# Moving weight clipping, skip scalings and value projections around a state scan on eight cores

## What was changed

The skip scalings go from VectorE (at k = 3) to GpSimd, ahead of its masks. Cuts 2 and 3 and floor 1 of the UP weights leave the scan's table: cut 2 goes ahead of the product with z, cut 3 and the floor behind the shifts, and cut 1 of DOWN goes to a later group. GpSimd's two products per state are issued in halves of 512 elements, each with its own semaphore step. The value projections 0 and 1 go to state 14, behind sum 13, and the total of the DOWN weights ahead of the last sum. Three of the four remainders of k (`take_rest`) and `weigh_rows(1)` go behind the first copies or scans, and `move_dots` ahead of `move_reach(1)`.

```diff
--- before.py
+++ after.py
@@ -213,11 +213,10 @@
         spread_work(act_work, "sum", DOWN, (52, 55, 57, 59))
         spread_work(dve_work, "cut", GATE, (20, 22, 24, 26))
         spread_work(dve_work, "floor", GATE, (23, 27))
-        spread_work(dve_work, "cut", UP, (44, 46, 49, 52))
-        spread_work(dve_work, "floor", UP, (47, 53))
+        spread_work(dve_work, "cut", UP, (44, 46))
+        spread_work(dve_work, "floor", UP, (48,))
         for w in range(len(TOTAL_AT)):
             at(dve_work, ET * TOTAL_AT[w] + ET - 1, "scale", w, 0)
-        at(dve_work, 3, "skip", None, 0)
         at(dve_work, 4, "shift", None, 0)
 
         taken = 0
@@ -249,7 +248,7 @@
             return ps[:, DECAY_BANKS[k // 2 % len(DECAY_BANKS)], (k % 2) * SQ:(k % 2 + 1) * SQ]
 
         def spread(row):
-            return row.unsqueeze(1).broadcast_to([P, ET, SQ])
+            return row.unsqueeze(1).broadcast_to([P, 2, SQ])
 
         def rows_of(n, c):
             return bc_rows[:, n // BC_GROUP % 2, c, n % BC_GROUP, :]
@@ -334,13 +333,13 @@
             load(x, "x", x_loaded)
             sp.wait_ge(k_lo, T)
             load_piece(UP, 1)
-            sp.wait_ge(prod_done, BC_GROUP)
+            sp.wait_ge(prod_done, 2 * BC_GROUP)
             load_rows(2)
 
             for i in range(2):
                 sp.wait_ge(w_cut, FIRST_CHUNK[GATE] + PIECE * (i + 1))
                 load_piece(DOWN, i)
-            sp.wait_ge(prod_done, 2 * BC_GROUP)
+            sp.wait_ge(prod_done, 2 * 2 * BC_GROUP)
             load_rows(3)
             sp.wait_ge(w_cut, FIRST_CHUNK[UP] + PIECE)
             load(ctxT, "ctx_kv", values_loaded)
@@ -465,14 +464,14 @@
             def sum_states(n):
                 if n == 0:
                     pe.wait_ge(k_rest, 4)
-                if n < DS - 1:
-                    pe.wait_ge(prod_done, n + 1)
                 for e in range(0, ET, 2):
+                    if n < DS - 1:
+                        pe.wait_ge(prod_done, 2 * n + e // 2 + 1)
+                    else:
+                        pe.wait_ge(prod_last, e // 2 + 1)
                     for skipped in (e, e + 1):
                         if n == SKIP_AT[skipped]:
                             mm(y_sum(skipped), skip_diag[:, skipped, :], u[:, 1, skipped, :], start=False, stop=False)
-                    if n == DS - 1:
-                        pe.wait_ge(prod_last, e // 2 + 1)
                     pair = prod[:, n % 2, e:e + 2, :].rearrange("p i c -> p (i c)")
                     mm(ps[:, e // 2, :], ident, pair, start=n == 0, stop=n == DS - 1).then_inc(ysum, 1)
 
@@ -494,9 +493,9 @@
             last.then_inc(rowsT_ps, 1)
             pe.wait_ge(rowsT_ready, 2)
             dot_rows(0)
-            move_reach(1)
             pe.wait_ge(dots_ready, 1)
             move_dots()
+            move_reach(1)
             dot_rows(1)
             move_reach(2)
 
@@ -513,12 +512,15 @@
                     dot_rows(n + 2)
                 if n + 3 < DS:
                     move_reach(n + 3)
-
-            pe.wait_ge(values_loaded, 32)
-            project(VALUE_BANKS[0], ctxT, w_v, 2, 0, vproj)
-            project(VALUE_BANKS[1], ctxT, w_v, 2, 1, vproj)
+                if n == DS - 2:
+                    pe.wait_ge(values_loaded, 32)
+                    pe.wait_ge(weighed_done, DS)
+                    project(VALUE_BANKS[0], ctxT, w_v, 2, 0, vproj)
+                    project(VALUE_BANKS[1], ctxT, w_v, 2, 1, vproj)
+
+            pe.wait_ge(start_ready, DS)
+            total_weight(DOWN).then_inc(moved_back, 1)
             sum_states(DS - 1)
-            total_weight(DOWN).then_inc(moved_back, 1)
             for e in range(ET):
                 pe.wait_ge(yg_ready, e + 1)
                 for t in range(TQ):
@@ -1117,32 +1119,29 @@
                 dve.wait_ge(w_cut, FIRST_CHUNK[w] + min((i + 1) * PIECE, N_CHUNK[w]))
                 ts(piece, piece, -1.0, None, ALU.max).then_inc(w_floored, 1)
 
-            def scale_skip():
-
-                dve.wait_ge(ident_loaded, 16)
-                for e in range(ET):
-                    ts(skip_diag[:, e, :], ident, skip[:, e:e + 1], None, ALU.mult)
-
-            weight_work = {"scale": lambda w, _: scale_weight(w), "skip": lambda *_: scale_skip(), "shift": lambda *_: shift(0, 0, slice(0, T)), "cut": cut_chunk, "floor": floor_piece}
+            weight_work = {"scale": lambda w, _: scale_weight(w), "shift": lambda *_: shift(0, 0, slice(0, T)), "cut": cut_chunk, "floor": floor_piece}
 
             weigh_rows(0)
-            for i in range(4):
-                take_rest(k_parts, i, k_r1, 0, k_hi, k_rest)
+            take_rest(k_parts, 0, k_r1, 0, k_hi, k_rest)
             copy_dots(0)
+            take_rest(k_parts, 1, k_r1, 0, k_hi, k_rest)
             copy_starts(0)
-            weigh_rows(1)
             for n in range(DS):
                 for e in range(ET):
                     k = n * ET + e
                     dve.wait_ge(start_ready, n + 1)
-                    dve.wait_ge(dbu_done, n + 1)
+                    dve.wait_ge(dbu_done, 2 * n + e // 2 + 1)
                     dve.wait_ge(da_ready, 2 * (k // 2 + 1))
                     if n >= 2:
-                        dve.wait_ge(prod_done, n - 1)
+                        dve.wait_ge(prod_done, 2 * (n - 1))
                     v.tensor_tensor_scan(hs[:, n % 2, e, :], decay(k), dbu[:, n % 2, e, :], starts[:, n % 2, e:e + 1], ALU.mult, ALU.add).then_inc(scan_done, 1)
-                    if e == 0 and n + 1 < DS:
+                    if n == 0 and e < 2:
+                        take_rest(k_parts, 2 + e, k_r1, 0, k_hi, k_rest)
+                    if n == 0 and e == 1:
+                        weigh_rows(1)
+                    if e == (0 if n else 2) and n + 1 < DS:
                         copy_dots(n + 1)
-                    if e == 2 and n + 1 < DS:
+                    if e == (2 if n else 3) and n + 1 < DS:
                         copy_starts(n + 1)
                     for kind, w, c in dve_work.get(k, ()):
                         weight_work[kind](w, c)
@@ -1158,6 +1157,7 @@
             scale_weight(DOWN)
             ts(cw, wscale[:, DOWN:DOWN + 1], tg[:, 1:2], 1.0 / QB, ALU.mult, ALU.mult)
             ts(uw, wscale[:, UP:UP + 1], FWHT_NORM, None, ALU.mult)
+            cut_chunk(UP, 2)
             for e in range(ET):
                 dve.wait_ge(gate_z, e + 1)
                 dve.wait_ge(ysum, 2 * (DS - 1) + e // 2 + 1)
@@ -1173,8 +1173,9 @@
                 aggregate(t)
             for t in range(TQ):
                 shift(1 + t, 1, slice(t, t + 1))
+            cut_chunk(UP, 3)
+            floor_piece(UP, 1)
             cut_chunk(DOWN, 0)
-            cut_chunk(DOWN, 1)
             for t in range(TQ):
                 dve.wait_ge(xn_ready, t + 1)
                 ins = v.tensor_reduce(amax[:, t:t + 1], xn[:, t, :], AX.X, ALU.max, apply_absolute_value=True)
@@ -1186,7 +1187,7 @@
             for t in range(TQ):
                 quantise_rows(xn, xq, ascale, t, xq_ready)
             link(ts(aun, amaxc, uw, 1.0 / QB, ALU.mult, ALU.mult))
-            for c in range(2, N_CHUNK[DOWN]):
+            for c in range(1, N_CHUNK[DOWN]):
                 cut_chunk(DOWN, c)
             for i in range(N_CHUNK[DOWN] // PIECE):
                 floor_piece(DOWN, i)
@@ -1412,6 +1413,9 @@
                 add_rotated(i, k_ta, k_tb, k_rot, k_roped, k_added)
 
             pool.wait_ge(packed_loaded, 16)
+            pool.wait_ge(ident_loaded, 16)
+            for e in range(ET):
+                g.tensor_scalar(skip_diag[:, e, :], ident, skip[:, e:e + 1], None, ALU.mult)
             pool.wait_ge(xdbl_ready, 1)
             for e in range(ET):
                 g.tensor_scalar(u[:, 0, e, :], u[:, 0, e, :], seq_mask, None, ALU.mult).then_inc(masked, 1)
@@ -1432,14 +1436,16 @@
                 pool.wait_ge(landed, times)
                 if n >= 2:
                     pool.wait_ge(scan_done, ET * (n - 1))
-                g.tensor_tensor(dbu[:, n % 2], du[:, 1], spread(rows_of(n, 0)), ALU.mult).then_inc(dbu_done, 1)
+                for e in range(0, ET, 2):
+                    g.tensor_tensor(dbu[:, n % 2, e:e + 2], du[:, 1, e:e + 2], spread(rows_of(n, 0)), ALU.mult).then_inc(dbu_done, 1)
 
             def weigh_states(n):
 
-                pool.wait_ge(scan_done, ET * (n + 1))
                 if n >= 2:
                     pool.wait_ge(ysum, 2 * (n - 1))
-                g.tensor_tensor(prod[:, n % 2], hs[:, n % 2], spread(rows_of(n, 1)), ALU.mult).then_inc(prod_done, 1)
+                for e in range(0, ET, 2):
+                    pool.wait_ge(scan_done, ET * n + e + 2)
+                    g.tensor_tensor(prod[:, n % 2, e:e + 2], hs[:, n % 2, e:e + 2], spread(rows_of(n, 1)), ALU.mult).then_inc(prod_done, 1)
 
             pool.wait_ge(du_ready, 1)
             drive(0)
```

## The computation

```python
def _ssm_forward(hidden_states, z, ...):            # hidden_states = ctx, z = layernorm(x)
    x = jnp.einsum('ed,bld->bel', in_proj_w, hidden_states)
    u = jax.nn.silu(causal_conv(x, conv_w) + conv_b)
    x_dbl = jnp.einsum('ke,bel->bkl', x_proj_w, u)   # dt_lo, Bm (16 states), Cm (16 states)
    delta = jax.nn.softplus(jnp.einsum('er,brl->bel', dt_proj_w, dt_lo) + dt_proj_b)
    A = -jnp.exp(A_log)
    def step(state, xs):
        d_t, B_t, C_t, u_t = xs
        dA = jnp.exp(d_t[..., None] * A)
        state = state * dA + (d_t * u_t)[..., None] * B_t[:, None, :]
        return (state, jnp.einsum('ben,bn->be', state, C_t))
    y = scan(step) + D * u                           # D * u is the "skip"
    return swapaxes(y * jax.nn.silu(z), 1, 2)

def weight_quant(w):                                 # gate, up, down: 512 x 2048 each
    scale = 1.0 / jnp.clip(jnp.mean(jnp.abs(w)), EPS)
    return jnp.clip(jnp.round(w * scale), -1.0, 1.0) / scale

x = x + jnp.tanh(g_xattn[0]) * ssm(ctx, layernorm(x))
x = x + jnp.tanh(g_ffn[0]) * bitnet_ffn(layernorm(x))      # silu(gate) * up, Hadamard, down
x = x + jnp.tanh(g_xattn[1]) * cross_attention(layernorm(x), ctx)   # 32 heads of 16, rotary positions
x = x + jnp.tanh(g_ffn[1]) * ternary_linear(layernorm(x))
```

## The kernel as it stood

| what | value |
| --- | --- |
| median of 3 runs | 337.37 us (336.01 to 338.5) |
| the profiled execution's own time | 337.32 us |
| its span, slowest core (all cores 332.6 to 335.5) | 335.5 us |
| busy over the span: PE / DVE / ACT / POOL | 255.5 / 262.0 / 197.8 / 139.5 us |
| mean granted TensorE clock, core 6 | 0.883 |
| first scan starts, last product of the scan ends | 54.62 us, 157.92 us |
| chain that ended last, by engine | PE 42%, DVE 27%, issue 10%, POOL 9%, ACT 8% |

### Profiler output for the unedited kernel

The page is one execution under the profiler, slowest core; times in us unless marked ns, Lnnn a source line. Parts: engine busy times, 40 slices in busy tenths (PEclk is TensorE's granted clock), DMA queues, the critical chain, the costliest instruction groups (busy, mean ns, idle before and its releaser), DMA issues.

```text
span 335.5 us, 4603 instructions; the slowest of 8 cores (332.6 to 335.5 us)
## 1 busy us (share of the span) xinstructions
PE 255.5 (76%) x1630; PEld 137.8 (41%) x1630; DVE 262.0 (78%) x432; ACT 197.8 (59%) x304; POOL 139.5 (42%) x109
## 2 busy tenths in 40 slices
PE   5997535297555873839869946498887999999995
PEld 2442224244242442513429916453431444445441
DVE  0698789989899889997589899944569788875575
ACT  1685868897677999867593210272351477676411
POOL 0017673579765997665311976201041111111010
PEclk9789958589969898787998996969996799999999
DMA  7999586002997912200053430473322220000001
GB/s 176 312 334 313 153 153 196 0 0 61 236 210 206 270 24 67 60 1 0 2 156 63 74 63 1 145 124 49 123 43 50 52 49 1 4 1 15 3 2 63
DMA packets 14075, 32.32 MB, mean 96 GB/s; under 512 B 2946, under 2 KB 3938, under 8 KB 13026
## 3 DMA queue, kind: packets, MB, share of 16 engines
q1 hardware_dynamic: 13476, 31.92, 37.2%
q0 software_dynamic: 576, 0.10, 0.2%
HBM read 26.57 MB, written 0.56 MB: 81 GB/s over the span
## 4 chain that ended last, share of the span: by engine, by line
PE 42%; DVE 27%; issue 10%; POOL 9%; ACT 8%; DMA 2%; DVEq 0%; POOLq 0%; SPq 0%
PE ps L670 6%; PE ps L704 5%; PE ps L650 4%; PE ps L401 4%; POOL work L1435 3%; POOL rows_values L1442 3%; DVE shared L1142 3%; PE ps L418 3%; PE ps L397 3%; PE ps L477 2%; DVE work L1320 2%; PE ps L596 2%; DMA shared<-in_w_in 2%; ACT work L829 2%; DVE work L1085 2%
## 5 line engine op out<-in xcount | busy, mean ns | idle before, releaser
L1320 DVE TENSOR_REDUCE work<-ps 128x1 f32<-128x512 f32 x64 | 41.6, 685 | 10.3 <-PE ps L650 10.1
L1442 POOL TENSOR_TENSOR rows_values<-shared,down 128x1024 f32<-128x1024 f32 x15 | 38.2, 2550 | 24.7 <-DVE shared L1142 24.7
L1142 DVE TENSOR_TENSOR_SCAN shared<-ps,rows_values,work 128x256 f32<-128x256 f32 x64 | 45.6, 736 | 2.9 <-POOL work L1435 1.6
L954 ACT ACTIVATE work<-ps 128x1024 f32<-128x1024 f32 x32 | 32.7, 1023 | 19.4 <-PE ps L704 19.0
L457 PE MATMUL ps<-work,rows_t 128*32 128x128 f32 x256 | 12.5, 323 | 36.8 <-DVE work L1085 36.8
L1435 POOL TENSOR_TENSOR work<-work,down 128x1024 f32<-128x1024 f32 x16 | 39.8, 2491 | 1.2 <-DVE work L1075 1.2
L841 ACT ACTIVATE ps<-work,packed 128x256 f32<-128x256 f32 x64 | 29.2, 461 | 17.7 <-DVE shared L1142 15.2
L477 PE MATMUL ps<-rows_values,ident_ones 128*128 128x512 f32 x64 | 36.2, 689 | 3.1 <-POOL rows_values L1442 3.1
L829 ACT ACTIVATE work<-work,packed 128x256 f32<-128x256 f32 x64 | 31.3, 495 | 3.5 <-DVE work L1074 3.5
L397 PE MATMUL ps<-gate 128*128 128x512 bf16 x104 | 27.3, 420 | 4.5 <-ACT work L903 3.3
L769 ACT ACTIVATE work<-work,packed,wrec 128x2048 f32<-128x2048 f32 x13 | 26.9, 2083 | 5.6 <-DVE wrec L1107 5.6
(11 more groups left out here) (200 smaller groups left out, 524.4 us busy)
## 6 DMA issues: line engine op xcount, KB each, us to landing
work<-in_gate SPq DMA_DIRECT2D x2, 2048.0 KB, 19.5
work<-in_up SPq DMA_DIRECT2D x2, 2048.0 KB, 18.7
down<-rows_hbm SPq DMA_DIRECT2D x8, 512.0 KB, 9.8
work<-in_down SPq DMA_DIRECT2D x2, 2048.0 KB, 11.4
work<-work SPq DMA_DIRECT2D x48, 64.0 KB, 2.5
work<-work SPq DMA_DIRECT2D x46, 32.0 KB, 2.0
work<-in_ctx_kv SPq DMA_DIRECT2D x2, 512.0 KB, 6.6
work<-in_x_all SPq DMA_DIRECT2D x1, 1024.0 KB, 18.3
```

The source lines that it names most:

```text
L954: f(pt[:, unit % 4].rearrange("p j c -> p (j c)"), ps[:, 2 + 2 * (unit % 2):4 + 2 * (unit % 2), :].rearrange("p a c -> p (a c)"), ACT.Exp, ...
L1142: v.tensor_tensor_scan(hs[:, n % 2, e, :], decay(k), dbu[:, n % 2, e, :], starts[:, n % 2, e:e + 1], ALU.mult, ALU.add).then_inc(scan_done, 1)
L1320: v.tensor_reduce(mx[:, t, h:h + 1], ps[:, n_max % 2, :], AX.X, ALU.max).then_inc(max_done, 1)
L1442: g.tensor_tensor(prod[:, n % 2], hs[:, n % 2], spread(rows_of(n, 1)), ALU.mult).then_inc(prod_done, 1)
```

## Measured

Run time went down by 2.4%.

| | kernel before | changed kernel |
| --- | --- | --- |
| median, 4 runs each | 337.94 us (336.01 to 339.14) | 329.78 us (329.29 to 330.21) |
| ratio | | 0.9757, 95% interval 0.9723 to 0.979 |
| spans of the cores, mean of 8 | 333.9 us | 325.2 us |

What follows compares the result with a forecast made beforehand. VectorE was taken to bind the scan mostly, ScalarE close to it. Skip scalings 3, cuts and floor 4, halved products 1, projections 2.5, less 2 behind the scan: 8.5 us faster, so 329.0 us, range 324.5 to 334.5.

Steps and rivals of the forecast that it cites:

- VectorE binds, ScalarE is close behind: State scan, about 55 to 158 us: VectorE busy 22.3 to 23.2 of each 25 us, ScalarE 20.8 to 23.7.
- the skip's 6.0 us: First scan window: VectorE sheds four skip scalings, 6.0 us; 3 us counted, as ScalarE has only 2.7 us left.
- The cuts and the floor give 4 of 5.6 us back in the scan, and cost 2 behind it: Scan: two cuts and a floor leave where ScalarE has 4.2 us slack, 4 us gained; behind the scan about 2 lost.
- The projections ahead are worth 2.5 us: End of scan: value projections, 3.60 us, no longer stand before the last sums, where VectorE waited 4.83 us; 2.5 us gained.
- Halved products cost the same in sum, let scans begin sooner and are worth 1 us: GpSimd's products in the scan: halves end 1.2 us sooner behind the last scan, scans begin on half the drive; 1 us.

## Review

### Why the prediction was right, and where it was not

The main cause of the 8.2 us: VectorE, which set the pace of the scan, lost work and waits. Undone one at a time, the changed kernel (ratio to the kernel before 0.9757) came to 0.9876 with the value projections back ahead of the last sum (4.0 us), 0.9835 with the skip scalings back between the scans (2.6 us), and 0.9796 with half of the UP cuts and a floor back in the scan (1.3 us, within the runs' scatter). With halved products counted at 2 us lost, these parts make 5.8 of the 8.2 us; 2.4 are assigned to none of them. Halved products and the reordered start gave nothing: 326.2 us with whole products beside a changed kernel of 328.8 to 329.8, and 328.2 us with the old start beside 328.8.

**"VectorE binds, ScalarE is close behind": right in the main.** With the scalings gone ScalarE is busy for all 25.00 us between 55 and 80, VectorE for 20.90, and between 61 and 80 us VectorE waited 1.7 us for ScalarE's decays. This is the likely reason why not all of the skip's 6.0 us came back. The reading passed over GpSimd, in the kernel before the busiest of the four between 105 and 130 us (24.11 us); it did not set the pace, as over the whole scan VectorE's scans waited for it for only 1.6 us (groups by form, 46 to 165 us):

```profile
L1142 DVE TENSOR_TENSOR_SCAN shared<-ps,rows_values,work 128x256 f32<-128x256 f32 x64 | 45.6, 736 | 2.9 <-POOL work L1435 1.6 <-ACT ps L841 1.1 <-issue 0.2
```

Putting the scalings back took 3.8 us in state 0 and gave 1.3 back in states 1 to 4, a net 2.5, where 3 was forecast. Those 6.0 us were hardly work: the four scalings, with VectorE as their engine but ahead of the scan, took 1.9 us together, most of it still beside GpSimd, and between the scans they stood until GpSimd's run of products ended. The Trainium skill, SBUF — State Buffer, section "Who interferes with whom", says that a VectorE tensor_scalar in a 2-port mode and a GpSimd instruction hold one pair of ports in turn, each for a whole instruction, and that the other blocks. That these instructions ran in that mode no run here shows, but the ends agree. A cut with only two elements left to treat lasted 4.12 us and ended at 86.61, with GpSimd's product at 86.59; a full cut of 1.2 us that began at 82.78 ended at 87.94, 1.1 us behind GpSimd's last product at 86.86. Both stood through more than one GpSimd instruction, though, so the wait can be longer than a single one.

**"The cuts and the floor give 4 of 5.6 us back in the scan, and cost 2 behind it": right in the parts, high in the net.** With them back, states 11 to 13 took 22.6 us in place of 18.3 to 18.8, and the stretch from the product with z to the first gate product 17.7 in place of 19.9. But the rest of the kernel was 1 us shorter as well, 153.3 in place of 154.3 to 154.6, so that of the net 2 us forecast at most 1.3 showed in the time. One cut was hidden behind the last sums: with the projections back in their old place it lay open and took 2.3 us.

**"The projections ahead are worth 2.5 us": right, a little low.** From the end of the last scan to the product with z the kernel before took 6.1 us, the changed one 3.2, with a cut hidden in it. The 4.0 us of the kernel with this part undone hold the cut that it also exposes.

**"Halved products cost the same in sum, let scans begin sooner and are worth 1 us": wrong.** This is the step that failed. Two halves took 2.50 us and a whole product 2.36. In the scan they are worth nothing: from the first scan to the product with z the cores took 98.2 and 98.5 us on average in two executions with halves and 97.7 with whole products, and with the cuts of the scan shrunk to two elements the scan took 88.5 us either way. Halves did end sooner, and states 14 and 15 took 7.2 in place of 8.5 us. But state 5 took 11.7 us in place of 9.4: there VectorE's first gate cut lasted 4.9 to 5.2 us on seven of eight cores, against 2.5 with whole products, because it did not get its turn between GpSimd's halves. That this wait, and not the cut's work, lengthens state 5 is shown twice. With the cuts shrunk to two elements, the first still lasted 4.1 us with halves and 1.4 with whole products, and state 5 took 9.0 and 6.3 us: the same 2.7 us apart. And on the one core of the changed kernel where the full cut took 1.26 us, state 5 took 9.0 us and not 12.0 to 12.2. Why the cut gets in on one core and not on the others stays open.

The 2 us by which whole products were faster lie behind the scan, and the mean of the cores shows only half of them. On each core the stretch from the first gate product to the end of the down projection takes about 45.6 or about 47.2 us. In the profiled executions five cores of eight had over 46 us in the changed kernel, all but one of these 47 or more, and with whole products two cores, both 46.1. Two cores of one execution of the changed kernel show how a lead is lost; in short windows (length, busy us of matmuls, weight loads, VectorE, ScalarE and GpSimd with their instructions, then the granted clock, the DMA share and GB/s), core 0, which is 1.7 us ahead, and one line of TensorE's timeline (start us, us, what, idle before):

```profile
201.00:204.00 3.00, 0.00 (x0) 0.00 (x0) 2.86 (x8) 2.06 (x2) 0.00 (x0) 0.90 1.10 359
204.00:207.00 3.00, 2.31 (x6) 1.02 (x8) 2.86 (x9) 2.03 (x3) 0.00 (x0) 0.50 1.02 152
207.00:210.00 3.00, 3.00 (x28) 2.74 (x26) 0.83 (x2) 2.16 (x3) 0.00 (x0) 0.50 0.66 113
...
204.69 2.77 PE L396 MATMUL ps<-gate 128*128 128x512 bf16 x6 [3.72 <-ACT work L905]
```

and core 2 of the same execution:

```profile
201.00:204.00 3.00, 1.68 (x16) 1.49 (x14) 2.86 (x8) 0.35 (x1) 0.00 (x0) 1.00 0.43 36
204.00:207.00 3.00, 0.99 (x5) 0.50 (x6) 2.86 (x8) 2.03 (x3) 0.00 (x0) 1.00 0.91 324
207.00:210.00 3.00, 2.51 (x28) 1.44 (x25) 2.56 (x5) 3.00 (x3) 0.00 (x0) 1.00 1.05 198
...
206.01 1.69 PE L396 MATMUL ps<-gate 128*128 128x512 bf16 x7 [3.33 <-ACT work L905]
```

On core 0 TensorE's matmuls stood still for 3.72 us from 201.0 on, and its clock had fallen to 0.50, 1.2 GHz, when they went on; on core 2 they stood still for 3.33 us, from 202.7 to 206.0, and the clock stayed at 1.00. So a pause like this need not bring the clock down, and what decides stays open. Both cores reach the end of the first down projection at the same 214.1 us: the earlier core's lead is gone. That halves cause it is not shown; it differs from core to core of one execution.

The sum came out at 8.5 forecast and 8.2 measured; that it is so close is luck, because the misses cancel. Up to the product with z 10.5 us had been counted, and 11.9 to 13.5 were won in two executions (mean of the cores); behind it 2 had been counted as lost, and about 3 were: 2.4 by the moved cuts and floor, 0.5 to 0.8 after the first gate product. Of what was won, the single undone parts, without the cut that is counted twice, sum to about 10. The likeliest place of the rest is the skip: in the kernel before, with whole products and the skip in it, state 0 took 11.1 us, 6.0 more than with halves, the same old start and no skip (5.1); with halves and the new start the skip made it only 3.8 us longer. The skip undone together with the halves was not run, so this is argued, not shown.

### What to carry to other kernels

Ask of an expensive small instruction on VectorE whether it works or stands: four 128x128 scalings cost 6.0 us beside GpSimd's products and 1.9 us ahead of the scan, and state 0 took the same 8.1 us whether they went there or to GpSimd. Making such an instruction smaller need not help: a cut of two elements still took 4.1 us. Work taken off the engine that sets the pace is worth only what the next engine leaves; here ScalarE was full in the first stretch of the scan. Projections that only later stages need belong in front of the last dependent sum's wait, not between that wait and the sum.

### What was not expected of the hardware

Splitting GpSimd's products in two cost little by itself, 2.50 us for two halves against 2.36 for a whole one, and saved nothing in the scan, though GpSimd's wait for VectorE fell from 24.7 to 12.7 us. One and the same cut in the same program took 1.26 us on one core and 4.9 to 5.2 on seven, and a cut of two elements 4.1 us: it ended with the last of GpSimd's halves. A core 1.7 us ahead of another lost its whole lead in 10 us, at a granted clock of 0.50 against 1.00, after a pause of TensorE of nearly the same length on both (3.7 and 3.3 us).
